# Row-maximum units of self-attention in a ring of three PSUM banks, with both chunks' outputs accumulated in one bank in turn

**Profile.** One profiled execution on the slowest core, in us unless ns is written; L12 is line 12 of the kernel. 1 busy time (PEld: TensorE's weight loads), 2 busy tenths in 40 slices (PEclk: granted clock), 3 DMA queues, 4 the chain that ended last, 5 costly groups with the idle time before them and its releaser, 6 DMA issues.

```text
span 854.4 us, 12615 instructions
## 1 busy us (share of the span) xinstructions
PE 759.0 (89%) x4025; PEld 390.4 (46%) x4051; DVE 460.7 (54%) x947; ACT 292.9 (34%) x453; POOL 169.8 (20%) x206
## 2 busy tenths in 40 slices
PE   4967658998998998979898998899999999989995
PEld 2633123333333333435571175465566666655563
DVE  1646748788888788244563585321133333332556
ACT  1522025555655554661115823011122222211221
POOL 5422011212112112231201200670000000017500
PEclk8999679999999999999977997999999999999998
DMA  9472930634724710300000079620022222223301
GB/s 270 135 149 93 198 67 3 111 48 68 112 38 74 109 41 0 76 1 0 2 5 4 2 262 348 208 105 25 12 76 86 87 86 86 86 65 103 102 25 49
DMA packets 75837, 72.96 MB, mean 85 GB/s; under 512 B 32063, under 2 KB 69772, under 8 KB 74252
## 3 DMA queue, kind: packets, MB, share of 16 engines
q1 hardware_dynamic: 67804, 59.70, 28.4%
q0 software_dynamic: 3072, 8.39, 3.1%
q10 hardware_dynamic: 4920, 4.35, 2.5%
HBM read 47.05 MB, written 25.03 MB: 84 GB/s over the span
## 4 chain that ended last, share of the span: by engine, by line
PE 73%; DVE 14%; issue 4%; ACT 4%; DMA 3%; SPq 1%; POOL 0%; another core or an unknown queue 0%; DVEq 0%; ACTq 0%
PE PS L1107 13%; PE PS L1149 10%; PE PS L858 8%; PE PS L797 7%; DVE tops L1277 7%; PE PS L1117 6%; PE PS L1168 5%; PE PS L844 5%; PE PS L985 3%; PE PS L1048 3%; PE PS L816 2%; PE PS L1001 2%; PE PS L945 2%; ACT region_r L718 2%; PE PS L1139 1%
## 5 line engine op out<-in xcount | busy, mean ns | idle before, releaser
L1277 DVE TENSOR_REDUCE tops<-PS 128x1 f32<-128x512 f32 (+3 forms) x304 | 185.5, 654 | 50.2 <-PE PS L802 31.4
L671 ACT ACTIVATE region_r<-PS 128x1024 f32<-128x1024 f32 (+2 forms) x192 | 145.8, 809 | 126.8 <-PE PS L844 125.4
L797 PE MATMUL PS<-region_r 96*128 96x512 bf16 (+3 forms) x384 | 114.0, 343 | 28.1 <-DVE tops L1277 21.5
L1107 PE MATMUL PS<-feat_b,region_s 128*128 128x512 f32 (+1 forms) x256 | 118.4, 609 | 0.8 <-DVE region_m L1639 0.8
L844 PE MATMUL PS<-region_r 128*128 128x512 bf16 (+3 forms) x362 | 84.1, 325 | 13.9 <-DMA region_r<-region_r 11.8
L797 PEld LDWEIGHTS PS<-region_r 96*128 96x128 bf16 x384 | 34.0, 99 | 131.6 <-DVE tops L1277 115.1
L1149 PE MATMUL PS<-region_r,region_m 128*128 x188 | 88.7, 594 | 0.4 <-ACT region_m L744 0.4
L858 PE MATMUL PS<-region_r 128*32 128x512 f32 (+3 forms) x768 | 81.4, 498 | 0.1
L548 POOL TENSOR_SCALAR_AFFINE_SELECT region_r<-region_r 128x512 f32<-128x512 f32 x64 | 40.7, 636 | 201.4 <-ACT region_r L671 201.3
L1587 DVE TENSOR_TENSOR region_w<-region_m,PS 128x512 f32<-128x512 f32 x32 | 21.9, 687 | 99.8 <-PE PS L1107 99.8
L1107 PEld LDWEIGHTS PS<-feat_b,region_s 128*128 128x128 f32 x256 | 50.1, 196 | 52.1 <-issue 50.5
(11 more groups left out here) (140 smaller groups left out, 856.2 us busy)
## 6 DMA issues: line engine op xcount, KB each, us to landing
region_r<-in_rw_dram SPq DMA_DIRECT2D x12, 1024.0 KB, 12.2
region_r<-q_parts_d SPq DMA_DIRECT2D x48, 128.0 KB, 4.8
region_r<-k_parts_d SPq DMA_DIRECT2D x48, 128.0 KB, 8.2
slots_x_d<-ntop SPq DMA_DIRECT2D x8, 768.0 KB, 10.6
region_m<-slots_x_d SPq DMA_DIRECT2D x47, 128.0 KB, 2.0
slots_y_d<-region_m SPq DMA_DIRECT2D x47, 128.0 KB, 1.7
q_parts_d<-region_m SPq DMA_DIRECT2D x8, 384.0 KB, 2.5
k_parts_d<-region_m SPq DMA_DIRECT2D x8, 384.0 KB, 2.6
```

Of the source, the lines that this page charges most:

```text
L671: act.activation(probs[:, st % A.slots, 2 * hp:2 * hp + 2, q0:CH], PS[:, 2 + 2 * hp:4 + 2 * hp, q0:CH], ACT.Exp, scale=SCALE).then_inc(s.e ...
L797: mm = pe.matmul(bank[:, a * w:(a + 1) * w], q_st[0:A.max_rows, p, h0 + a, i * P:(i + 1) * P], k_st[0:A.max_rows, p, h0 + a, kc * CH:kc * ...
L1107: mm = pe.matmul(PS[:, 2 * (h % 2) + w, :], ws[:, k, h * P:(h + 1) * P], feat_b[:, k, bass.ds(n * CH, CH)], start=(k == 0), stop=(k == KD ...
L1277: v.tensor_reduce(tops[:, h0:h0 + nh, i, kc], PS[:, bank0 + k % 2, 0:nh * w].rearrange("p (a w) -> p a w", a=nh), AX.X, ALU.max).then_inc( ...
```

**Starting point.**

- median of 3 runs: 857.85 us (855.32 to 859.39)
- profiled execution: 856.15 us, span 854.4 us
- TensorE busy: 759.0 us (89%)
- VectorE busy: 460.7 us (54%)
- ScalarE busy: 292.9 us (34%)
- chain that ended last: PE 73%, DVE 14%, issue 4%, ACT 4%, DMA 3%
- unit matmuls, L797: 384 in 114.0 us, idle before them 28.1 us
- unit reductions, L1277: 304 in 185.5 us, idle before them 50.2 us

**Reference program.**

```python
q, k, v = to_heads(q), to_heads(k), to_heads(v)        # 16 heads of 16, T = 1024
q = q * gate[None, :, :, None]
scores = jnp.einsum('bhqd,bhkd->bhqk', q, k) / scale
scores = jnp.where(causal, scores, -jnp.inf)
attn = jax.nn.softmax(scores, axis=-1)
out = jnp.einsum('bhqk,bhkd->bhqd', attn, v)
return out.transpose(0, 2, 1, 3).reshape(B, T, D) @ w_out
...
x = _layernorm(x + attention(x))
```

**Modification.** Three things change together. The units go round the banks 0, 1 and 7 instead of 0 and 1, so unit k waits until unit k-3 is reduced instead of unit k-2; the turned maxima are the last place of each round and stay in bank 7. Both chunks' outputs go to bank 6, so the values of a chunk's first step wait until VectorE has turned the output of the chunk before. VectorE turns an output ahead of the step's units instead of behind them. The units of turn 0 keep banks 6 and 7.

```diff
+FIRST_BANKS, UNIT_BANKS, TOP_BANK, OUT_BANK = (6, 7), (0, 1, 7), 7, 6
...
-            def max_unit(A, s, n, p, k, bank0=0):
+            def max_unit(A, s, n, p, k, banks=UNIT_BANKS):
                 i, kc, h0, nh, w = A.units[k]
-                pe.wait_ge(s.unit_taken, (A.nu + 1) * n + max(0, k - 1))
-                bank = PS[:, bank0 + k % 2, :]
+                ring = len(banks)
+                pe.wait_ge(s.unit_taken, max(0, k + 1 - ring) if banks is FIRST_BANKS else (A.nu + 1) * n + k + 1 - ring)
+                bank = PS[:, banks[k % ring], :]
...
                 def turn_tops(n):
                     pe.wait_ge(s.tops_ready, n + 1)
-                    pe.transpose(PS[:, A.nu % 2, 0:P], ntop[:], idf[:]).then_inc(s.unit_ready, 1)
+                    pe.transpose(PS[:, TOP_BANK, 0:P], ntop[:], idf[:]).then_inc(s.unit_ready, 1)
...
                         if j == 0:
 
                             pe.wait_ge(s.staged, n + 1)
-                            pe.wait_ge(s.o_taken, CPB * n + (c + 1))
+                            pe.wait_ge(s.o_taken, CPB * n + (CPB + c))
                     for h in (2 * hp, 2 * hp + 1):
-                        mm = pe.matmul(PS[32 * h:32 * h + 32, 6 + c, q0:CH], v_st[:, p, j, h, :],
+                        mm = pe.matmul(PS[32 * h:32 * h + 32, OUT_BANK, q0:CH], v_st[:, p, j, h, :],
...
-                    v.transpose(o_blk[:, c, :], PS[:, 6 + c, :]).then_inc(s.o_taken, 1)
+                    v.transpose(o_blk[:, c, :], PS[:, OUT_BANK, :]).then_inc(s.o_taken, 1)
...
                     first = n == 0
+                    for back, c in A.output_at(st, A.take_lag):
+                        if not (first and back):
+                            take_output(n - back, c)
                     if ahead:
                         for quarter in range(4):
                             for k in A.units_of(st, quarter, first and ahead == 1):
                                 take_unit(A, s, n + ahead, k)
                         if st == A.unit_steps - 1:
                             fold_tops(n + 1)
-                    for back, c in A.output_at(st, A.take_lag):
-                        if not (first and back):
-                            take_output(n - back, c)
```

More of the change, by code:

```diff
@@ L137 @@
 SELF = Attention()
+FIRST_BANKS, UNIT_BANKS, TOP_BANK, OUT_BANK = (6, 7), (0, 1, 7), 7, 6
+assert (SELF.nu + 1) % len(UNIT_BANKS) == 0 and UNIT_BANKS[SELF.nu % len(UNIT_BANKS)] == TOP_BANK
 def decoder_layer(nc, x, xT, ctxT, mask, w_qkv, gate_raw, gate_pick, phase, w_out, w_q, b_q, w_k, b_k, xk_rows, w_v, b_v,
@@ L811, in first_units @@
                 for k in ks:
-                    max_unit(SELF, ss, 0, 0, k, 6)
+                    max_unit(SELF, ss, 0, 0, k, FIRST_BANKS)
             def out_tile(g, t, w, bank):
@@ L1272, in split, with take_unit @@
                 take_rest(first + len(makes) - 1)
-            def take_unit(A, s, n, k, bank0=0):
+            def take_unit(A, s, n, k, banks=UNIT_BANKS):
                 i, kc, h0, nh, w = A.units[k]
+                bank = banks[k % len(banks)]
                 v.wait_ge(s.unit_ready, (A.nu + 1) * n + k + 1)
-                v.tensor_reduce(tops[:, h0:h0 + nh, i, kc], PS[:, bank0 + k % 2, 0:nh * w].rearrange("p (a w) -> p a w", a=nh),
+                v.tensor_reduce(tops[:, h0:h0 + nh, i, kc], PS[:, bank, 0:nh * w].rearrange("p (a w) -> p a w", a=nh),
                                 AX.X, ALU.max).then_inc(s.unit_taken, 1)
@@ L1281, in first_units @@
                 for k in ks:
-                    take_unit(SELF, ss, 0, k, 6)
+                    take_unit(SELF, ss, 0, k, FIRST_BANKS)
             v.wait_ge(gate_out, 4)
@@ L1331, in split_tops @@
                     v.wait_ge(s.top_rows_in, 48 * n)
-                    src = PS[0:GH * QT, A.nu % 2, 0:P]
+                    src = PS[0:GH * QT, TOP_BANK, 0:P]
                     v.tensor_copy(ntop_p[0:GH * QT, 0, :], src).then_inc(s.top_split, 1)
```

**After the run.** The kernel now needs 2.6% less time.

The changed kernel takes 835.51 us (median of 6 runs, 832.89 to 837.43) against 858.40 us (6 runs, 854.75 to 859.83) of the kernel before on the same chip. The ratio is 0.9738, 95% interval 0.9707 to 0.9769, so it is faster by 2.6%, 22.9 us by the medians. The forecast was 846 us with a range of 838 to 857 us: the side was right, the size was not, and the time lies outside the range.

What follows compares the result with a forecast made beforehand. The prediction took TensorE and VectorE to hold each other up, with TensorE becoming the limit first: 2.5 us gained less 0.7 us lost, net 1.8 us in about seven turns, some 12 us, giving 846 us, range 838 to 857 us.

Steps and rivals of the forecast that it cites:

- TensorE and VectorE hold each other up, and neither is full: Self-attention turn of 32.92 us: in 25 us TensorE is busy 23.33 and VectorE 20.54, each waiting for the other.
- The ring: Third unit bank in self-attention, letting TensorE leave one more unit before the values: gain of 2.5 us per turn.
- The single output bank and the moved turning together: At both chunk changes of a turn, values wait 0.4 us longer for the turning; partly hidden, counted as 0.7 us.
- The last turn stays as it is: Self-attention's last turn, which has no units, was expected to keep its time, like the rest of the kernel.
- The other side: Self-attention: TensorE limits throughout, waits only move, 16 chunk changes cost 0.7 us or more each: 868 us; chance slower 0.13.

**Why the prediction was right in direction and too small.**

The change makes the kernel 2.6% faster, 858.4 to 835.5 us, where 846 us was forecast, with a range of 838 to 857 us. Two things make the gain.

**The main cause is the third unit that TensorE may leave ahead of VectorE.** (A unit is a block of scores that TensorE writes to a bank and VectorE reduces to maxima; a turn is the self-attention of four heads, in two chunks of queries, and units are made beside seven of the eight; the values are what TensorE multiplies the weights with.) With everything else of the change in place but only two units ahead, in the same three banks, the kernel took 850.22 us; with three, 835.51 us. The seven turns with units took 231.0 us with two ahead and 215.3 us with three. While TensorE multiplies the values, 1.06 us for a full step, it makes no unit; two waiting units, reduced in 0.65 us or less each, don't last until the next one is made, and VectorE stood idle for 0.61 us. In the other direction the weight loads of the next units waited until a bank was free. In two turns at a granted clock of 1.00 the third unit brought VectorE's waits for units from 7.3 to 4.7 us, and the weight loads that waited for VectorE from 54 to 22.

The Trainium skill, in "Perfetto Trace Analysis", section "Matmuls", says that independent matmul groups should rotate through different banks so that their evacuation overlaps the next matmuls. The runs here agree when the groups that may stand unreduced are counted: a third bank with still only two units ahead took 850.22 us, as much as two banks (850.28 us), and with three ahead 835.51 us. The Trainium skill, in the same page's section "Optimization Strategy", reads the same gap repeating for a stretch, on the engine that should be saturated, as a possible sign that there is no room for the next tile. The trace agrees, though here neither engine was saturated: VectorE's gaps of 0.61 to 0.63 us behind the long values came back turn after turn with two units ahead, and shrank to 0.31 and 0.35 us with three. Two others in each turn, 0.68 and 0.76 us and ended by a unit with its causal mask, stayed.

**The second cause is the place of the turning,** VectorE's transposition of a finished output out of its bank. With it moved ahead of the step's units and nothing else changed, the kernel took 847.53 us, 9 us less than before.

Point by point:

- *TensorE and VectorE hold each other up, and neither is full.* Right. TensorE was busy for 60.17 us of two turns of 65.83 us, and both waited for each other.
- *The ring is worth 2.5 us a turn, because TensorE becomes the limit.* The size is right: from the kernel with the new order, one output bank and two unit banks to the whole change, seven turns went from 232.1 to 215.3 us, 2.4 us a turn, of which about 0.4 us is that the first two units no longer wait for the split maxima. Luck has a part in it. The 2.5 us were 2.2 us of TensorE's recorded idle time a turn and a little for what the tails of matmul records hide, and about 1.4 us of such idle time went already with the order alone. The ring then brought two turns from 63.73 us with TensorE busy for 60.38 to 58.97 us with 56.88: a turn lost 0.6 us of recorded idle time, and 1.75 us of recorded busy time. That TensorE becomes the limit fits the changed kernel's trace, where its unit matmuls no longer wait for VectorE and 1.7 of its 2.1 us of idle time in two turns are waits for the turning. Its 96% of busy time is no proof, since it was 96% with two units ahead as well.
- *The single output bank and the moved turning together cost 0.7 us a turn.* This is the step that failed, and in sign. The late start of the values was foreseen well enough: 0.4 us at each change of chunk was forecast, and the recorded waits in the changed kernel are 0.53 and 0.31 or 0.32 us. But with two unit banks the single output bank cost only 1.1 us in seven turns, by one trace of each. And of the move of the turning only the cost was counted. It had a gain of its own: the turning left the place beside values of 0.42 us, where TensorE stood still behind it for 0.65 and 0.99 us, for one beside values of 1.06 us. Seven turns went from 238.9 to 231.0 us by that. So the term was -7.9 + 1.1 = -6.8 us for seven turns, about -1.0 us a turn, and not +0.7: some 12 us of error. The stall was in the trace before, and was taken only as something that would hide a part of the cost.
- *The last turn stays as it is.* Wrong by a little: it went from 36.3 to 37.5 us. It has no units; VectorE turns an output there right behind the addition of a tile that TensorE has just made, and the values of the next chunk start 0.15 us after the turning has ended. TensorE stood idle for 0.58 and 0.80 us at the two changes of chunk.
- *The other side, with the waits only moved, at 868 us.* This did not come. A part of it shows when the turning stands behind the units that TensorE issues ahead of the values: with that one place changed the kernel took 852.93 us, TensorE waiting 1.73 us and VectorE 1.19 us at one change of chunk.

The sum: forecast 7 x (2.5 - 0.7) = 12.6 us; measured 7 x (2.4 + 1.0) - 1.2 = 22.6 us. The split between ring and output bank holds for adding the parts in this order. No run has three units ahead and two output banks, so what the single bank costs in the changed kernel stays open; its values wait 1.7 us for the turning in two turns, against 0.9 us with two unit banks.

**What to carry to other kernels.**

Where two engines pass buffers to each other and both also do other work in program order, see whether the queue holds as much work as the producer's longest interruption: here it lacked one unit, and a third in place of two was worth 15 us (850.22 to 835.51 us). Look at where the consumer's side jobs stand, too; here a job of 0.7 us cost next to nothing beside a product of 1.06 us and stalled the producer beside one of 0.42 us, and moving it was worth 9 us without any new buffer. A buffer shared in turn was cheap where both engines had other work queued while it changed hands, 0.2 us a turn, and cost 1.5 us in the turn where they had not (both with two unit banks).

**What was not expected of the hardware.**

TensorE's recorded busy time is no floor for a turn. Two turns held 426 recorded matmuls in both kernels, at a granted clock of 1.00, yet their busy time fell from 60.17 to 56.88 us. The records themselves kept their length (605 ns for the full values in both, 386 and 382 ns for a full unit): a record's tail overlaps the next one when it follows at once (before, a unit's record from 270.40 us lasts 0.39 us and the next one starts at 270.63), and counts as busy by itself when it doesn't. Weight loads of units waited for VectorE 51 times before and 22 times after. With the order alone they waited 53 times, and the busy time was 60.42 us, no less than before. So a turn became 3.43 us shorter, where TensorE's recorded idle time before was only (65.83 - 60.17) / 2 = 2.8 us of it.
